# Moving one multiply of a weighted segment sum from VectorE to GpSimd

**Trace summary.** One profiled execution on the slowest core, in us unless ns is written; L12 is line 12 of the kernel. 1 busy time (PEld: TensorE's weight loads), 2 busy tenths in 40 slices (PEclk: granted clock), 3 DMA queues, 4 the chain that ended last, 5 costly groups with the idle time before them and its releaser, 6 DMA issues. The chain is left out here.

```text
span 7751.4 us, 196095 instructions
## 1 busy us (share of the span) xinstructions
PE 5254.5 (68%) x47611; PEld 4074.7 (53%) x47611; DVE 4170.7 (54%) x19425; ACT 3084.0 (40%) x5488; POOL 3492.0 (45%) x4859
## 2 busy tenths in 40 slices
PE   0014444444444488839999999999968881999981
PEld 0014444444444377626666666666647760888860
DVE  0043343443443588742455554445468879888852
ACT  0013333333333355522344444444435541666640
POOL 0007777777777311104677777777721110122110
PEclk9965555555555576655899999999976665999985
DMA  3435555555555477614577776777747750000000
GB/s 39 22 67 144 144 146 145 144 146 145 145 145 145 112 224 225 191 50 120 166 196 198 196 197 191 197 198 197 198 127 225 223 157 30 1 0 0 0 17 17
DMA packets 1052657, 1013.92 MB, mean 131 GB/s; under 512 B 312876, under 2 KB 843921, under 8 KB 1051642
## 3 DMA queue, kind: packets, MB, share of 16 engines
q1 hardware_dynamic: 897456, 589.34, 27.4%
q0 software_dynamic: 155136, 423.83, 21.2%
HBM read 770.51 MB, written 243.84 MB: 131 GB/s over the span
## 5 line engine op out<-in xcount | busy, mean ns | idle before, releaser
L596 POOL DMA_INDIRECT counts<-tab_p,idx x1616 | 1536.9, 951 | 1065.2 <-ACT idx L920 573.1
L596 POOL DMA_INDIRECT counts<-tab_pr,idx x1616 | 1566.5, 969 | 818.2 <-issue 538.8
L829 PE MATMUL pz<-win,pieces 32*128 32x64 f32 x3232 | 784.2, 420 | 990.6 <-DMA counts<-tab_p,idx 960.2
L829 PEld LDWEIGHTS pz<-win,pieces 32*128 32x128 f32 x3232 | 717.5, 323 | 1050.3 <-issue 1039.6
L868 ACT ACTIVATE pieces<-pieces,iota_col 32x512 f32<-32x512 f32 x404 | 289.0, 715 | 1192.6 <-DMA win<-tab_q 1192.6
L1141 POOL TENSOR_TENSOR acc<-acc,pieces 128x32 f32 x808 | 198.6, 246 | 1163.0 <-issue 1059.2
L661 DVE BATCH_NORM_STATS2 st<-pz 128x6 f32<-128x64 f32 x1616 | 251.8, 218 | 855.2 <-PE pz L801 853.7
L1221 PE MATMUL pz<-counts,pieces 128*128 128x286 bf16 x4557 | 682.6, 284 | 0.1
L899 ACT ACTIVATE pieces<-pu,eub 128x512 f32<-128x512 f32 x404 | 277.6, 687 | 985.6 <-PE pu L790 985.6
L801 PE MATMUL pz<-wv,pieces 128*128 128x65 f32 x3232 | 652.0, 285 | 0.0
L800 PE MATMUL pz<-wz,pieces 96*128 96x65 f32 x3232 | 629.3, 278 | 0.8 <-ACT pieces L899 0.8
(11 more groups left out here) (275 smaller groups left out, 9934.5 us busy)
## 6 DMA issues: line engine op xcount, KB each, us to landing
kept_d<-counts SPq DMA_DIRECT2D x808, 256.0 KB
counts<-kept_d SPq DMA_DIRECT2D x808, 256.0 KB
pieces<-rel_d SPq DMA_DIRECT2D x808, 64.0 KB
counts<-srcp_d SPq DMA_DIRECT2D x808, 64.0 KB
counts<-tab_p,idx POOLq DMA_INDIRECT x1616, 3.5
counts<-tab_pr,idx POOLq DMA_INDIRECT x1616, 3.1
win<-tab_qs SPq DMA_DIRECT2D x404, 24.0 KB
win<-tab_q SPq DMA_DIRECT2D x404, 8.0 KB
```

Of the source, the lines that this page charges most:

```text
L596: pool.indirect_dma_start(out=rows_gat[:, u, j, 0:width], out_offset=None, in_=table, in_offset=bass.IndirectOffsetOnAxis(ap=idx[:, par, u ...
L829: last = nc.tensor.matmul(pz[u % 2][:, j * ED:(j + 1) * ED], tT[ED:WE, u, j * P:(j + 1) * P], win[ED:WE, u, 0:ED], start=True, stop=True)
```

**Old kernel.**

| What | Value |
|---|---|
| Time, median of 3 runs | 7687.29 us (7683.39 to 7753.18) |
| Profiled execution: its own time | 7753.18 us |
| Profiled execution: its span in the trace | 7751.4 us |
| VectorE busy, from 3000 to 3100 us | 87.37 us of 100 |
| TensorE matmuls busy, from 3000 to 3100 us | 84.80 us of 100 |
| ScalarE busy, from 3000 to 3100 us | 57.32 us of 100 |
| GpSimd busy, from 3000 to 3100 us | 16.67 us of 100 |
| DMA engines' mean busy share, from 3000 to 3100 us | 0.72, at 223 GB/s |

**Task.**

```python
def _gcn(x, W, b, row, col, ew):
    xw = x @ W
    deg = jax.ops.segment_sum(ew, col, num_segments=N) + 1.0
    dinv = jax.lax.rsqrt(deg)
    norm = dinv[row] * ew * dinv[col]
    agg = jax.ops.segment_sum(norm[:, None] * xw[row], col, num_segments=N)
    agg = agg + (dinv * dinv)[:, None] * xw
    return agg + b
```

**Patch.** GpSimd does the multiplication of `win_hit` by the weights, with the same waits. It does it ahead of its additions, and the additions of a step now follow the multiplication of the next step. VectorE's waits are moved to where the data now comes from.

```diff
@@ VectorE's stream
-                    for s_ in (s_hot, s_pick, s_w, s_hit):
+                    for s_ in (s_pick, s_w, s_hit):
                         dve.sem_inc(s_, CREDIT)
...
                     def weigh(it):
                         dve.wait_ge(s_pick, done(it * U + U - 1))
+                        dve.wait_ge(s_hot, done(it - 1))
                         nc.vector.tensor_tensor(wr[:, :], wd[:, :], ew[:, ds(it * NS, NS)], ALU.mult).then_inc(s_w, 1)
-
-                    def hot_of(it, par):
-                        dve.wait_ge(s_w, done(it))
-                        dve.wait_ge(s_hit, done(it))
-                        dve.wait_ge(s_sum, sums_to((it - 2) * U + U - 1))
-                        nc.vector.tensor_tensor(hotw[:, par, :, :], win_hit,
-                                                wr[:, :].unsqueeze(1).broadcast_to([P, SW, NS]),
-                                                ALU.mult).then_inc(s_hot, 1)
 
                     def step(it, par, k, before, left):
                         window_hits(it)
                         for u in range(U):
                             pick(it, u)
                         weigh(it)
-                        hot_of(it, par)
                     two_by_two(dve, step)
@@ GpSimd's stream
                     pool.sem_inc(s_acc, CREDIT + U)
-
-                    def step(it, par, k, before, left):
+                    pool.sem_inc(s_hot, CREDIT)
+
+                    def hot_of(it, par):
+                        pool.wait_ge(s_w, done(it))
+                        pool.wait_ge(s_hit, done(it))
+                        pool.wait_ge(s_sum, sums_to((it - 2) * U + U - 1))
+                        nc.gpsimd.tensor_tensor(hotw[:, par, :, :], win_hit,
+                                                wr[:, :].unsqueeze(1).broadcast_to([P, SW, NS]),
+                                                ALU.mult).then_inc(s_hot, 1)
+
+                    def adds(it, par):
                         pool.wait_ge(s_staged, done(it))
                         firsts = bases_of(POOL, it)
                         for u in range(U):
...
                             pool.wait_ge(s_acc, done(i - 1 + U))
                             nc.gpsimd.tensor_tensor(a, a, folded[:, par, u * SW:(u + 1) * SW],
                                                     ALU.add).then_inc(s_acc, 1)
+
+                    def step(it, par, k, before, left):
+                        hot_of(it, par)
+                        if before:
+                            adds(it - 1, 1 - par)
                     two_by_two(pool, step)
+                    adds(STEPS - 1, 0)
```

**Forecast.** GpSimd's order was taken to bind: a 16.1 us chain, less about 1.3, plus about 0.1, gives 14.9 us for two steps, 7.45 each; 345 to 365 us more over 202 steps makes about 8040 us, range 7880 to 8180.

**After the run.** Slower: a run takes 8.2% more time than it did.

| What | Before | After |
|---|---|---|
| Median of 12 runs each, us | 7813.18 (7683.39 to 8282.66) | 8406.36 (8280.0 to 8607.24) |
| Ratio, after to before | | 1.0817, 95% interval 1.0755 to 1.088 |
| Span of the profiled execution, us | 7751.4 | 8278.3 |
| Mean step in the first and second stage, us | 5.85 and 5.88 | 8.82 and 8.88 |
| VectorE busy, 3000 to 3100 us | 87.37 | 49.58 |

The times of both kernels scatter, and the ratio rests on their undisturbed runs, so it is not the quotient of the two medians. The kernel became 8.2% slower. The step is the time between the first and the last product of a stage, divided by 100. The two differences, 2.97 and 3.00 us, make 597 us. The spans differ by only 527 us, because the profiled execution of before took 68 us longer between the two stages (3268.0 to 5752.9 us, against 3563.8 to 5980.7 us after).

A forecast was written before the change was run, and what follows sets the result against it.

The forecast's parts named there:

- That VectorE set the pace: Weighted-sum stages: VectorE's products start 5.72 us apart and it is busy 87 to 88% of the stretches.
- taking 0.69 us from it would not speed up the step: VectorE's next comparison writes the only buffer the moved product reads, so it still waits for that product.
- forecast growth: Step of the weighted-sum stages: 7.45 us against 5.72 or a little less, 1.7 to 1.8 us more over 202 steps.
- The product's price: Moved product on GpSimd: estimated 0.55 to 1.1 us; the slower product adds about 0.1 us to the two-step chain.
- Two short additions of 11 and 32 elements: GpSimd additions, 233 ns for 11 elements and 246 for 32, extrapolated to about 0.54 us for 512.
- The chain that closes the loop: Product, matmuls, transfers, ScalarE's one-hots, folded sums' copy, last addition, product two steps later: 16.1 us before, 14.9 after.
- The way to the other side: Chain has slack; VectorE and GpSimd's loop sets about 5.6 us, near 7665 us; faster by over 1%: chance 0.04.

**Why the direction was right and the size was not.**

**The main cause of the slowdown** is GpSimd's order, not its speed. GpSimd runs in order; it now does the product of a step, then the additions of the step before, then the next product. The additions need the folded sums, and TensorE folds them only behind the sums that the last product feeds. So each product waits for a whole round through TensorE, ScalarE and GpSimd. With the additions put one product later, the product still on GpSimd, the time was only 1.07% above that of before, in place of 8.2%. With the product left on VectorE and only made to wait for the same additions, the time was 6.3% above before.

**That VectorE set the pace, and that taking 0.69 us from it would not speed up the step: right.** VectorE's busy time fell from 87.37 to 49.58 us of 100, and the step rose from 5.87 to 8.85 us. VectorE still waits for the product, since its next comparison writes the buffer that the product reads. Even with the additions put one product later, the step was 6.09 us: VectorE waits out a product of 1.16 us, in place of 0.69 us of its own. The step before was read from one pair of products, 5.72 us apart, where the mean was 5.87 us; this makes the forecast growth about 0.15 us a step too large.

**The product's price, estimated at 0.55 to 1.1 us and entered at about 0.8: too low.** It took 1.157 us on GpSimd. The Trainium skill, page "GPSIMD Engine Reference", section 3.1 (Elementwise — side-by-side cycle accounting), has about 2.6 cycles per element for an operation with two inputs; an estimate by that and the 1.2 GHz of its example is 1.11 us for 512 elements, and the trace agrees within 5%. Two short additions of 11 and 32 elements were too small to carry a line to 512. In this kernel it is a small error, 0.36 us a step or about 70 us.

**The chain that closes the loop: the wrong one was followed, and this is the step that failed.** The prediction let the additions of a step wait for the product of that same step, two products earlier, through the transfers that its sums free and ScalarE's one-hots, at 14.9 us for two steps. Two steps took 17.7 us. In the trace after, the one-hots end at 3003.60 us, and the copy of the folded sums starts only at 3005.59 us, released by the fold's matmuls; in all 34 steps from 2850 to 3150 us this copy waited for the fold, 2.3 us on average. The fold of a step stands in TensorE's stream behind the sums of the next step, and these wait for the latest product. So the loop that binds closes within one step: product 1.16, then 0.12, sums 1.88 until the fold starts, fold 2.05 until the copy, copy 0.28, 1.61 to the first addition, additions 1.50, and 0.30 to the next product; 8.90 us in all. Two tests bear this out: reading the four addresses ahead of the wait took the 1.61 us gap down to 0.25 us and the step to 7.45 us, and the order alone, with a 0.69 us product, gave 8.22 us. The prediction's chain is real, but it had time to spare: it bound in one step of the run with the look-ups done twice, where two steps took 15.01 us (3002.94 to 3017.95 us).

**TensorE's part of the loop had no term for a fallen clock.** The prediction read its chain off the kernel before, where the granted clock was 0.68 from 3000 to 3100 us, and had no term for the fold. With TensorE waiting 2.8 to 3.1 us a step for the product, the granted clock was 0.50 throughout, the lower level of 1.2 GHz. These groups are the sums (32 matmuls a step) and the folds (8 a step) in the first stage, from 2650 to 3200 us before and from 2650 to 3450 us after:

```profile
L1063 PE MATMUL pz<-counts,pieces 128*32 128x128 f32 x2828 | 152.4, 384 | 0.0
...
L1072 PE MATMUL pd<-counts,pieces 128*128 128x32 f32 x696 | 124.8, 332 | 0.0
```

```profile
L1063 PE MATMUL pz<-counts,pieces 128*32 128x128 f32 x2784 | 167.8, 417 | 251.1 <-POOL pieces L1131 251.1
L1072 PE MATMUL pd<-counts,pieces 128*128 128x32 f32 x688 | 164.0, 402 | 0.0
```

The sums of a step took 1.72 us on average before and 1.93 us after, a fold 1.43 and 1.91 us. That is about 0.7 us a step, or some 140 us over 202 steps: half of the 1.40 us by which the step (8.85 us) passed the forecast (7.45 us). At the lengths of before the loop would still take some 8.2 us, an estimate from these rows, so the other half is the loop itself. With the look-ups done twice, so that TensorE had work in its idle time, the clock rose to 0.77; in a step whose sums ran in 1.11 us and whose fold in 1.08 us the loop closed in 7.25 us, and the mean steps fell to 7.88 and 8.00 us. So the fall of the clock is shown to be part of the cost, in a single execution; its whole price was not isolated, because the added matmuls take time of their own, the clock did not reach full speed on average, and the transfers' chain began to bind in some steps.

The Trainium skill, page "TensorE: Matmul & The Clock Gate", Part 1 (The HAM clock gate), says that the chip sets TensorE's clock by how busy it has recently been, between 1.2 and 2.4 GHz. The traces before and after agree: with matmuls busy 84.80 us of 100 the granted clock was 0.68, with 65.75 us it was 0.50. The busy share alone does not order all runs, though: from 2900 to 3200 us it was 236.28 us of 300 at a clock of 0.50 with the addresses read early, and 230.19 us at 0.77 with the look-ups done twice.

**The way to the other side, that the chain has slack and the loop of VectorE and GpSimd alone sets the step: it did not happen.** The chain through transfers and one-hots did have slack, but the loop through the fold took its place. A loop of VectorE and GpSimd alone, of 6.09 us, appears only when the additions are put later.

**What to carry to other kernels.**

An in-order engine that takes over an operation brings all its other waits with it: before moving work to an idle engine, write down what stands ahead of it in that engine's stream, and follow what that waits for until it comes back to the moved operation. If it does come back, the loop's length is the new step, and every gap on it counts, even reads of addresses that were free before; the cure is to let the dependent work run a step later, which here took 8.2% back to 1.07%. When the loop makes TensorE wait, its matmuls may run at the lower clock: here 0.50 with the whole change, with the order alone and with the addresses read early, and 0.64 from 2700 to 3200 us where the additions came later. Durations of the busy kernel are then too short a price.

**What the runs showed of the hardware that was not expected.**

- Work that is not needed can shorten a step: with each look-up matmul done twice, in one execution, the granted clock went from 0.50 to 0.77 and the mean step from 8.85 to about 7.94 us.
- Four addresses read from a table by GpSimd behind its wait kept the first addition 1.61 us away from the data; read ahead of the wait, 0.25 us.
- A product of 128 x 512 elements of mixed types took 1.157 us on GpSimd and 0.69 us on VectorE, a ratio of 1.67. VectorE stood idle during the product on GpSimd, waiting for it, so what the two engines cost each other side by side is not shown.
